# Field pairs in new chunks around seven large fields, new instruction orders, and one tile's layer 2 turned with layer 3 on VectorE

**Profiler page.** One profiled execution on the slowest core, in us unless ns is written; L12 is line 12 of the kernel. 1 busy time (PEld: TensorE's weight loads), 2 busy tenths in 40 slices (PEclk: granted clock), 3 DMA queues, 4 the chain that ended last, 5 costly groups with the idle time before them and its releaser, 6 DMA issues.

```text
span 66.8 us, 1065 instructions
## 1 busy us (share of the span) xinstructions
PE 60.9 (91%) x340; PEld 34.9 (52%) x340; DVE 45.4 (68%) x106; ACT 36.1 (54%) x78; POOL 38.4 (57%) x44
## 2 busy tenths in 40 slices
PE   2999999879959993999999999999999999999970
PEld 1332232121213241644656776678778888998830
DVE  4439958999999899999998965076552641285120
ACT  0854999999997897442979840500345200222110
POOL 1288688688688688688688688688687500000000
PEclk9999999999999999999999999999999999999999
DMA  0699999999999999999998211011021100000000
GB/s 0 142 371 368 386 376 385 378 392 389 378 359 404 373 383 381 383 378 374 363 375 289 61 29 29 20 33 26 20 44 25 20 20 0 0 0 10 0 0 1
DMA packets 6217, 13.31 MB, mean 199 GB/s; under 512 B 1714, under 2 KB 2355, under 8 KB 6212
## 3 DMA queue, kind: packets, MB, share of 16 engines
q1 hardware_dynamic: 4610, 11.85, 48.9%
q0 software_dynamic: 1280, 1.31, 7.2%
q10 hardware_dynamic: 322, 0.08, 0.5%
HBM read 13.23 MB, written 0.00 MB: 198 GB/s over the span
## 4 chain that ended last, share of the span: by engine, by line
PE 57%; POOL 16%; DMA 11%; issue 6%; DVE 6%; ACT 1%
PE h_ps L580 31%; POOL gathered L298 16%; DMA gathered<-large,gid_sb 8%; PE look_ps L600 6%; PE pair_ps L554 4%; DVE row_sums L803 3%; PE turn_ps L612 3%; DMA gid_sb<-gather_ids 3%; PE pair_ps L612 3%; PE h_ps L590 3%; PE turn_ps L529 2%; DVE large_sums L845 1%; PE look_ps L622 1%; PE look_ps L519 1%; PE pair_ps L489 1%
## 5 line engine op out<-in xcount | busy, mean ns | idle before, releaser
L298 POOL DMA_INDIRECT gathered<-large,gid_sb x40 | 38.2, 954 | 14.4 <-issue 11.9
L580 PE MATMUL h_ps<-z,w_sb 128*128 128x256 f32 (+2 forms) x88 | 22.6, 391 | 1.0 <-DVE z L881 1.0
L803 DVE TENSOR_REDUCE row_sums<-tables_sb 128x16 f32<-128x1024 f32 (+3 forms) x17 | 18.8, 1126 | 1.1 <-DMA tables_sb<-tables 1.0
L580 PEld LDWEIGHTS h_ps<-z,w_sb 128*128 128x128 f32 (+2 forms) x88 | 15.4, 190 | 4.8 <-issue 1.8
L333 ACT ACTIVATE onehot<-h_ps,consts_sb 128x1024 bf16<-128x1024 f32 x14 | 15.1, 1112 | 1.4 <-PE h_ps L480 1.4
L454 PE MATMUL pair_ps<-zeros 128*128 128x512 bf16 x36 | 10.6, 391 | 0.0
L881 DVE TENSOR_TENSOR z<-pair_ps,left 128x256 f32<-128x256 f32 (+1 forms) x11 | 4.5, 421 | 4.6 <-ACT left L366 4.5
L366 ACT ACTIVATE left<-pair_ps 128x256 f32<-128x256 f32 x12 | 4.2, 381 | 3.9 <-PE pair_ps L554 3.7
L353 ACT ACTIVATE sums_t<-turn_ps 128x256 bf16<-128x256 f32 x9 | 3.2, 381 | 5.3 <-PE turn_ps L529 3.8
L480 PE MATMUL h_ps<-row_query,match_w 32*128 32x512 bf16 x28 | 5.7, 400 | 0.0
L454 PE MATMUL turn_ps<-zeros 128*128 128x512 bf16 x10 | 4.4, 631 | 1.2 <-DVE zeros L922 1.2
(11 more groups left out here) (70 smaller groups left out, 63.7 us busy)
## 6 DMA issues: line engine op xcount, KB each, us to landing
tables_sb<-tables SPq DMA_DIRECT2D x6, 640.0 KB, 8.8
tables_sb<-tables SPq DMA_DIRECT2D x7, 512.0 KB, 8.0
w_sb<-w SPq DMA_DIRECT2D x6, 256.0 KB, 7.7
gathered<-large,gid_sb POOLq DMA_INDIRECT x40, 2.4
tables_sb<-tables SPq DMA_DIRECT2D x2, 320.0 KB, 8.3
w_sb<-w SPq DMA_DIRECT2D x1, 512.0 KB, 7.1
sel_sb<-selectors SPq DMA_DIRECT2D x2, 192.0 KB, 7.6
rid_sb<-row_ids SPq DMA_DIRECT2D x1, 256.0 KB, 3.1
```

What stands on the lines that cost most here:

```text
L298: pool.indirect_dma_start(out=gathered[:, t, n, :], out_offset=None, in_=large[n], in_offset=bass.IndirectOffsetOnAxis(ap=gid_sb[:, k:k + ...
L580: last = nc.tensor.matmul(h1_units(half, m), w1_sb[0:rows, c, m * P:(m + 1) * P], z[0:rows, c, cols], start=(n < 2 and m % 2 == 0), stop=( ...
L803: step(nc.vector.tensor_reduce(row_sums[:, f0:f1, 0:blocks], tables_sb[:, a:b, :].rearrange("p (f c) d -> p f c d", c=blocks), op=ALU.add, ...
```

**Old kernel.**

| | before |
|---|---|
| time, median of 3 | 68.41 us |
| profiled execution: time / span | 68.63 / 66.8 us |
| TensorE (PE) busy | 60.9 us, 91%, `keep_warm` among it |
| VectorE (DVE) busy | 45.4 us, 68% |
| ScalarE (ACT) busy | 36.1 us, 54% |
| GpSimd (POOL) busy | 38.4 us, 57% |
| `layer1` matmuls of 256 columns | 88 records, 22.6 us |
| granted TensorE clock | full in all 40 slices |
| gathers (POOL) | 40, from 3.0 to 52.1 us, one every 1.25 us |
| DMA engines busy | 90% or more from about 3 to 35 us |

**Computes.**

```python
e = jnp.stack([tbl_0[ids[:, 0]], ..., tbl_38[ids[:, 38]]], axis=1)   # 512 x 39 x 64
s = jnp.sum(e, axis=-1)                                               # 512 x 39
z = s[:, ROW] * s[:, COL]                                             # 741 pairs, i < j
h = jnp.concatenate([z, dense_ctx], axis=1)                           # 512 x 757
h = jnp.maximum(h @ W_top1 + b_top1, 0.0)                             # 512
h = jnp.maximum(h @ W_top2 + b_top2, 0.0)                             # 256
y = h @ W_top3                                                        # 1
```

**Change tried.** The first half's first gather lot takes seven large fields instead of six. Pairs are sorted anew: chunk 1 holds pairs that need those seven fields and the small ones of groups 0 to 3, other chunks follow, and `STEPS` and `COPIES` are reordered (half 1 of chunk 1 goes to the end, half 1 of chunk 2 comes early). The instruction lists of TensorE, VectorE, ScalarE and the load queue are reordered to match. Layer 2 of tile 0 of half 1 is turned, and its bias, ReLU and layer 3 are done by VectorE as those of half 0 are; this makes a third output store. The core of the diff, with the orders of TensorE and VectorE where they differ most:

```diff
-LOTS = [(0, 0, 6), (0, 6, NL), (1, 0, 6), (1, 6, 7)]
+LOTS = [(0, 0, 7), (0, 7, NL), (1, 0, 6), (1, 6, 7)]
...
-CHUNK_PAIRS = [105, 126, 128, 128, 128, 126]
+CHUNK_PAIRS = [105, 126, 126, 128, 128, 128]
...
-        when[f] = (0, 0, 0, 0, 1, 1, 3, 4)[g]
+        when[f] = (0, 0, 0, 0, 2, 2, 3, 4)[g]
     for n, f in enumerate(LARGE):
-        when[f] = 2 if n < 6 else 3 if n < 7 else 5
+        when[f] = 1 if n < LAST else 5
     pairs = [(i, j) for i in range(NUM_FIELDS) for j in range(i + 1, NUM_FIELDS)]
-    pairs.sort(key=lambda pair: max(when[f] for f in pair))
+    def order_of(pair):
+
+        a, b = sorted(when[f] for f in pair)
+        first = min(LARGE.index(f) if f in LARGE else NL for f in pair)
+        if a == 1 and 1 < b < 5:
+            return (5, 0, first) if first == LAST - 1 else (max(b, 3), 2, first)
+        return b, 1, first
+
+    pairs.sort(key=order_of)
...
-STEPS = [(0, 0, 0), (0, 1, 0), (1, 0, 1), (1, 1, 1), (2, 0, 2), (3, 0, 3), (4, 0, 4), (5, 0, 4), (2, 1, 5), (3, 1, 6),
-         (4, 1, 6), (5, 1, 6)]
+STEPS = [(0, 0, 0), (0, 1, 0), (1, 0, 1), (2, 0, 2), (2, 1, 2), (3, 0, 3), (4, 0, 4), (5, 0, 4), (3, 1, 5), (4, 1, 5),
+         (1, 1, 6), (5, 1, 6)]
 STAGES = 7
 
-COPIES = [(0, 0), (0, 1), (1, 0), (1, 1), (2, 0), (3, 0), (4, 0), (5, 1), (6, 1)]
+COPIES = [(0, 0), (0, 1), (1, 0), (2, 0), (2, 1), (3, 0), (4, 0), (5, 1), (6, 1)]
...
-        def h2_ps(h, m):
-            return look_ps[:, m * HALF:(m + 1) * HALF] if h == 0 else turn_ps[:, 0:HALF] if m == 0 else pair_ps[:, 0, 0:HALF]
-
-        y_ps = look_ps[0:1, 0:HALF]
+        def h2_ps(tile):
+            return turn_ps[:, 0:HALF] if tile == 2 else look_ps[:, tile * HALF:(tile + 1) * HALF]
+
+        def h2_last_ps(m):
+            return h1_ps[:, 3, 0:P] if m else pair_ps[:, 0, 0:P]
+
+        y_ps = h1_ps[0:1, 2, 0:P]
 
...
+            sp.dma_start(out[0:HALF, :].rearrange("(p t) a -> p (t a)", t=2), y_tiles[:, 0:2]).then_inc(out_stored, 16)
             sp.wait_ge(y_ready[1], 1)
-            sp.dma_start(out[HALF:, :].rearrange("b a -> a b"), y[:, :]).then_inc(out_stored, 16)
-            sp.wait_ge(out_stored, 32)
+            sp.dma_start(out[HALF:HALF + P, :], y_tiles[:, 2:3]).then_inc(out_stored, 16)
+            sp.wait_ge(y_ready[2], 1)
+            sp.dma_start(out[HALF + P:, :].rearrange("b a -> a b"), y[:, :]).then_inc(out_stored, 16)
+            sp.wait_ge(out_stored, 48)
 
...
-                        last = nc.tensor.matmul(h2_ps(1, m)[:, t * P:(t + 1) * P], w2_sb[:, k, m * P:(m + 1) * P],
-                                                h1[:, k, cols], start=(k == 0), stop=(k == HIDDEN1 // P - 1),
-                                                skip_group_check=True)
+                        if t == 0:
+                            last = nc.tensor.matmul(h2_ps(2), h1[:, k, cols], w2_sb[:, k, :], start=(k == 0),
+                                                    stop=(k == HIDDEN1 // P - 1), skip_group_check=True)
+                        else:
+                            last = nc.tensor.matmul(h2_last_ps(m), w2_sb[:, k, units], h1[:, k, cols], start=(k == 0),
+                                                    stop=(k == HIDDEN1 // P - 1), skip_group_check=True)
                     last.then_inc(layer2_done[1], 1)
 
-            def layer3(t):
-                if t == 0:
-                    pe.wait_ge(y_ready[0], 2)
+            def layer3():
                 for k in range(HIDDEN2 // P):
-                    pe.wait_ge(h2_ready[t][k], 1)
-                    last = nc.tensor.matmul(y_ps[:, t * P:(t + 1) * P], consts_sb[:, F_W3 + k:F_W3 + k + 1],
-                                            h2[:, k, t * P:(t + 1) * P], start=(k == 0), stop=(k == HIDDEN2 // P - 1),
-                                            skip_group_check=True)
+                    pe.wait_ge(h2_ready[k], 1)
+                    last = nc.tensor.matmul(y_ps, consts_sb[:, F_W3 + k:F_W3 + k + 1], h2[:, k, :], start=(k == 0),
+                                            stop=(k == HIDDEN2 // P - 1), skip_group_check=True)
                 last.then_inc(layer3_done, 1)
 
...
             select(0)
             select(1)
+            unit(14)
+            late(0)
+            layer1(0, 0)
+            layer1(0, 1)
             unit(15)
-            layer1(0, 0)
-            late(0)
-            layer1(0, 1)
             layer1(0, 2)
+            place(0)
+            late(1)
             layer1(0, 3)
-            late(1)
+            layer1(1, 0)
+            select(2)
             lookups(4)
             lookups(5)
-            layer1(1, 0)
             layer1(1, 1)
+            layer1(1, 2)
+            layer1(1, 3)
+            late(2)
             collect(4)
             collect(5)
-            late(2)
-            layer1(1, 2)
-            select(2)
+            layer1(2, 0)
+            late(3)
             select(3)
-            place(0)
-            late(3)
-            layer1(1, 3)
-            layer1(2, 0)
+            select(4)
+            layer1(2, 1)
             late(4)
-            layer1(2, 1)
-            select(4)
             layer1(2, 2)
-            lookups(6)
             layer1(2, 3)
             layer1(3, 0)
             layer1(3, 1)
+            lookups(6)
...
             layer1_tile(0)
             spread_last(1)
+            layer2_turned(1, 1)
             layer2_turned(1, 2)
             layer2_turned(1, 3)
             layer2(0)
             layer1_tile(1)
-            layer3(0)
             layer2(1)
-            layer3(1)
+            layer3()
 
...
+            def top_of_tiles(half, tiles):
 
                 dve.wait_ge(top_loaded, 16)
-                dve.wait_ge(layer2_done[0], 2)
-                for m in range(2):
-                    step(nc.vector.tensor_tensor(biased[:, m, :], h2_ps(0, m), top_sb[:, 0, :], ALU.add))
+                dve.wait_ge(layer2_done[half], len(tiles))
+                for k in tiles:
+                    step(nc.vector.tensor_tensor(biased[:, k, :], h2_ps(k), top_sb[:, 0, :], ALU.add))
                 dve.wait_ge(dve_steps, chain[0])
-                for m in range(2):
-                    nc.vector.scalar_tensor_tensor(weighted[:, m, :], biased[:, m, :], 0.0, top_sb[:, 1, :], ALU.max, ALU.mult,
-                                                   accum_out=y_tiles[:, m:m + 1]).then_inc(y_ready[0], 1)
+                for k in tiles:
+                    nc.vector.scalar_tensor_tensor(weighted[:, k, :], biased[:, k, :], 0.0, top_sb[:, 1, :], ALU.max, ALU.mult,
+                                                   accum_out=y_tiles[:, k:k + 1]).then_inc(y_ready[half], 1)
 
...
             keep_block(2)
             keep_block(3)
-            sum_lot(0)
             sum_rows(4, 1)
             sum_rows(5, 0)
+            sum_lot(0)
             multiply_pairs(0)
+            multiply_pairs(1)
+            cast_lot(0)
+            split_lot(0)
             sum_rows(5, 1)
             cast_rows(2)
-            multiply_pairs(1)
             split_rows(2)
             sum_rows(6, 0)
             keep_block(4)
             keep_block(5)
-            cast_lot(0)
-            split_lot(0)
+            multiply_pairs(2)
             sum_rows(6, 1)
-            multiply_pairs(2)
             cast_rows(3)
+            sum_lot(1)
+            sum_fields(7, 0, NS - 3, NS - 2)
             multiply_pairs(3)
+            multiply_pairs(4)
             split_rows(3)
-            sum_fields(7, 0, NS - 3, NS - 2)
-            sum_lot(1)
-            multiply_pairs(4)
-            cast_lot(1)
+            sum_rows(7, 1)
             keep_block(6)
-            split_lot(1)
-            sum_rows(7, 1)
             cast_rows(4)
             split_rows(4)
+            cast_lot(1)
+            split_lot(1)
+            keep_block(7)
             multiply_pairs(5)
-            keep_block(7)
             multiply_pairs(6)
             multiply_pairs(7)
             sum_lot(2)
@@ -996,10 +1007,10 @@
             spread_sums(1)
             multiply_last(1)
             relu1_tile(0)
-            top_of_half0()
-            relu2(0, 1)
+            top_of_tiles(0, [0, 1])
+            top_of_tiles(1, [2])
             relu1_tile(1)
-            relu2(1, 1)
+            relu2(1)
 
 
```

More of the change, by code:

```diff
@@ L77, in chunks_of_pairs @@
     assert len(chunks[-1]) == CHUNK_PAIRS[-1] and len(last) == 3
-    assert all(when[f] <= c for c in range(CHUNKS) for pair in chunks[c] for f in pair)
-    return chunks
-STEPS = [(0, 0, 0), (0, 1, 0), (1, 0, 1), (1, 1, 1), (2, 0, 2), (3, 0, 3), (4, 0, 4), (5, 0, 4), (2, 1, 5), (3, 1, 6),
-         (4, 1, 6), (5, 1, 6)]
+    assert all(order_of(pair)[0] <= c for c in range(CHUNKS) for pair in chunks[c])
+    assert all(f in SMALL or LARGE.index(f) < LOTS[2][2] for c in (3, 4) for pair in chunks[c] for f in pair)
+    return chunks
+STEPS = [(0, 0, 0), (0, 1, 0), (1, 0, 1), (2, 0, 2), (2, 1, 2), (3, 0, 3), (4, 0, 4), (5, 0, 4), (3, 1, 5), (4, 1, 5),
+         (1, 1, 6), (5, 1, 6)]
 STAGES = 7
```

(146 more changed lines are left out.)

15 lines of the change are left out of this document (3 added, 12 removed).

**Outcome.** Slower: a run takes 7.3% more time than it did.

The changed kernel took 74.63 us (median of 4; 73.16 to 76.39), the kernel before on the same chip 68.45 us (68.40 to 68.66). The ratio is 1.073, 95% interval 1.064 to 1.082. Ratios are taken over the faster executions of a kernel alone: here over two of the four, 73.16 and 73.82 us at a mean granted clock of 0.965 and 0.962, without 75.44 and 76.39 us at 0.946 and 0.940.

A forecast was written before the change was run, and what follows sets the result against it. The prediction took the end as layer 1's start plus TensorE's work: 0.3 - 0.45 - 0.1 - 0.15 + 0.15 = about -0.25 us, so 68.2 us, with a range of 67.6 to 68.9 us.

The forecast's parts named there:

- the start of layer 1: First product on VectorE, behind the first gather lot's sum: two more gathers start it near 26.1 us, costing 0.3 us.
- TensorE's work: TensorE from about 26.3 to 64 us: hardly idles, so trimming its work moves the end; twelve steps keep their number.
- work won: On TensorE after layer 1 starts: layer 3, copy and switches save 0.7 us, less 0.15 us of stalls.
- Layer 3 of tile 0 leaving TensorE: Just before the last layer 2: TensorE gave it 0.5 us, nearly all won as VectorE's ReLU runs beneath matmuls; minus 0.45 us.
- the narrower copy: At the end of the kernel: the last copy is half as wide, minus 0.1 us.
- fewer switches: On TensorE: fewer changes from small bf16 matmuls back to fp32 ones, minus 0.15 us.
- stalls: VectorE, full between 26 and 39 us, puts row sums ahead of masks TensorE wants: small new stalls, plus 0.15 us.
- The strongest rival named: First lot's gathers land 0.6 us later still, VectorE passing it to every step: 68.8 us; no separate chance, slower overall 0.29.

**Why the prediction was wrong.**

The prediction was 68.2 us (67.6 to 68.9), faster by 0.2 us. The kernel took 74.63 us. Its sum was the start of layer 1 plus TensorE's work. The step that failed is that nothing else could move: the sum has no term for the end behind the last store and none for TensorE's clock, and it has the start too small. In the profiled executions the loss of 4.6 us is 2.9 us of tail, 1.66 us of halved clock and 1.05 us of later start, less 1.02 us of work won (the last three with the kernel whose idle time was filled as the step between). In the median of the four executions, 1.5 us above the profiled one, the halved clock weighs more: filling the idle time took 3.1 us off, about as much as the tail.

**The main cause: the output stores (not in the sum at all).** The prediction's sum ends with the last store's issue: it put the end behind it at no change, without a reason, and passed over the third store that the change adds. That store writes one column of results, 128 pieces of 4 bytes, issued 3.1 us before the last one. A store of such pieces is complete only 7.2 us after its issue; the kernel ended at 4.4 us behind its last issue instead of 1.5 us, a loss of 2.9 us. Without that store, and likewise with both column stores made one of 12-byte pieces, the 1.5 us came back. In the kernel before, writing one column instead of two in its column store, so as many pieces of 4 bytes instead of 8 and half the bytes, made it 2.2% slower (69.88 us, ratio 1.022, interval 1.016 to 1.029). In the traces the packets of such a store had moved within 2.3 us of its issue, so most of the 7.2 us is a wait for its completion. The Trainium skill (DMA: Bandwidth & Descriptors, Anatomy of one DMA) puts the fixed cost of a DMA issued through GpSimd at about 2.0 us, most of it the receipt of the write in the target memory. The stores here are issued by SyncE: the last one of 512 bytes in one piece was complete 1.1 us after its issue (0.3 us of issue and 0.8 us of wait), and a 4-byte column store took 7.2 us. The same page (Specifications) says that transfers under 512 B are done as a read, a modification and a write. The pieces of 8 and 12 bytes here are under it too and were not held up like this, so that rule doesn't by itself explain the step. Why 4 bytes differ is open.

**The granted clock (not in the sum either).** The prediction assumed that TensorE would run as before from its first product on. TensorE had ended its earlier work at the same place as before, and the later start of layer 1 let it idle for 2.16 us instead of 1.04 us; within 1.5 us after that the granted clock was 0.50 (the 1.2 GHz level), for 3.2 us in the profiled execution. With nine matmuls of zeros in the gap and nothing else changed, layer 1 began nearly at the same time (27.32 instead of 27.44 us), the clock stayed at 1.00, the last store was issued 1.66 us earlier (65.34 instead of 67.00 us), and the time fell from 74.63 to 71.53 us (ratio to the kernel before 1.043 instead of 1.073). The half clock lasted over 6 us in a profile of the kernel without its second store, which costs about 3 us; such lengths fit the scatter of 73.16 to 76.39 us, but the slower executions of the changed kernel left no trace. The length of the idle time alone doesn't settle it: with 1.74 us the clock stayed full in one trace of the kernel before with two 4-byte stores, and in 5 of 14 later executions of the unchanged kernel before the mean granted clock was 0.975 and the time 69.0 to 70.1 us, with no trace of where. The Trainium skill (TensorE: Matmul & The Clock Gate, Part 1) says that the engine's clock is throttled by default and that activity releases it; the traces agree, with 1.00 where the gap was filled and 0.50 behind the gap where it was not. The row that would have warned was in the profile before: the idle time of 1.04 us that stood ahead of the first layer 1 matmul, which any later start makes longer.

**The start of layer 1 (mechanism right, size wrong).** The prediction let two more gathers delay the first product by 0.3 us, from 25.80 to about 26.1 us; it came at 26.97 us, 1.2 us later. Two intervals of 1.25 us were right. But the transfer was taken as a constant 5.7 us, as for the twelfth gather, and it was 6.6 us for the fourteenth. Five more traces show the same: the twelfth took 5.6 us in two of them, the fourteenth 6.4 to 6.7 us in three. The sum itself was also short: two intervals behind 22.79 us is 25.3 us, and with 1.05 us for the summing that is 26.3 us, or 0.5 us later, not 0.3 us. With the first two products put ahead of the lot, which they do not need, and the stores joined, layer 1 began at 24.69 us and the kernel took 67.59 us.

**The work won (right sign, half the size).** Layer 3 of tile 0 leaving TensorE (0.45 us), the narrower copy (0.1 us) and fewer switches (0.15 us) were put at 0.7 us, less 0.15 us of stalls. With the idle time filled, the way from the first layer 1 matmul to the last issue is 38.0 us against 39.0 us: 1.0 us won. Of it, 0.5 us lies behind the last layer 1 matmul (61.54 to 65.28 us before, 63.72 to 66.98 us after), where 0.55 us had been forecast for layer 3 and the copy together. The other 0.5 us lies in the reordered steps ahead of it, where switches and stalls had been put at nothing in sum; which step brings it was not isolated.

**The strongest rival named** was gathers landing another 0.6 us late, for 68.8 us. The lot did land 0.7 us behind the 25.3 us expected, but the later start as a whole is 1.05 of the 4.6 us; the 1.66 us of halved clock followed from it, through the idle time, and the 2.9 us of tail did not.

**What to carry to other kernels.**

Count a new output store by when it completes, not when it is issued: keep its pieces wider than one fp32 number, or issue it well ahead of the last one (here it takes 7 us). When an order changes, look where TensorE will wait, and keep its filling matmuls there. What stands first in an in-order list behind a DMA should be what needs it: two products moved ahead of a sum on VectorE, with the stores joined, turned a loss of 7% into a gain of 1.3%.

**What the runs showed that was not expected.**

- A column store of 128 pieces of 4 bytes was complete 7.2 us after its issue in four kernels, whatever stood before it, though its packets had moved within 2.3 us; pieces of 8 bytes took at most 5.4 us and of 12 bytes at most 4.2 us.
- A wait on a semaphore that several stores raise is named by the profile after the last of them, which was not the one it waited for.
- Idle times of 2.16 to 2.61 us on TensorE were followed by 3 to 7 us at half the clock in three traces, starting between 0.5 us before and 1.5 us after work began again; one of 1.74 us was not.
- With the DMA engines busy, the gather that layer 1 waited for took 5.6 to 5.7 us to land when it was the twelfth, and 6.4 to 6.7 us when it was the fourteenth, over seven traces.
